# Two graph layers on 8 cores: biases inside the bank clearing, degrees computed in two places, and new orders of work on every engine

**Profiler page.** One profiled execution on the slowest core, in us unless ns is written; L12 is line 12 of the kernel. 1 busy time (PEld: TensorE's weight loads), 2 busy tenths in 40 slices (PEclk: granted clock), 3 DMA queues, 4 the chain that ended last, 5 costly groups with the idle time before them and its releaser, 6 DMA issues.

```text
span 132.9 us, 2772 instructions; the slowest of 8 cores (129.5 to 132.9 us)
## 1 busy us (share of the span) xinstructions
PE 119.5 (90%) x789; PEld 109.0 (82%) x789; DVE 92.4 (70%) x259; ACT 60.9 (46%) x127; POOL 21.9 (16%) x31
## 2 busy tenths in 40 slices
PE   4966999999789899999989999999999999999900
PEld 4854989788479889999978887788889999999900
DVE  1407040345999998767999999578999874749962
ACT  2633601539999754001053656615627434450270
POOL 4000000000000000002222000000382199800340
PEclk9998556999999999959999999999999999999985
DMA  3999999000009558600000000000000000000044
GB/s 82 158 281 271 331 292 266 22 2 2 0 16 317 145 70 308 258 2 0 0 0 5 0 2 0 0 0 7 0 0 0 5 2 0 0 5 0 0 149 170
DMA packets 7282, 10.53 MB, mean 79 GB/s; under 512 B 475, under 2 KB 3940, under 8 KB 7268
## 3 DMA queue, kind: packets, MB, share of 16 engines
q1 hardware_dynamic: 6836, 9.84, 24.8%
q10 hardware_dynamic: 432, 0.52, 2.0%
HBM read 9.31 MB, written 1.05 MB: 78 GB/s over the span
## 4 chain that ended last, share of the span: by engine, by line
PE 61%; issue 11%; DVE 10%; ACT 7%; DMA 4%; SPq 2%; DVEq 1%; POOLq 1%; POOL 1%; ACTq 0%
PE banks L267 54%; DMA bk_in<-L_gnn_bk 4%; PE banks L279 3%; ACT attn L623 2%; ACT attn L628 2%; DVE stats L949 2%; SPq L201 1%; DVE mean_var L944 1%; PE banks L323 1%; ACT big_hi L563 1%; DVE xw L1026 1%; PE banks L291 1%; DVE big_lo L798 1%; DVE xw L922 1%; DVE x L959 1%
## 5 line engine op out<-in xcount | busy, mean ns | idle before, releaser
L1256 POOL TENSOR_TENSOR rstd<-var,minus_half 128x2 f32<-128x2 f32 x12 | 8.7, 727 | 106.0 <-DVE var L953 106.0
L267 PE MATMUL banks<-two_hi,big_hi 128*128 128x258 f32 x32 | 9.4, 294 | 1.9 <-DVE big_lo L798 1.4
L563 ACT ACTIVATE two_hi<-x 128x256 fp32r<-128x256 f32 x8 | 3.3, 418 | 16.6 <-DVE x L959 16.6
L267 PE MATMUL banks<-one_hi,big_hi 128*128 128x256 f32 x32 | 9.9, 308 | 0.0
L267 PE MATMUL banks<-one_lo,big_hi 128*128 128x256 f32 x32 | 9.8, 306 | 0.0
L267 PE MATMUL banks<-one_hi,big_lo 128*128 128x256 f32 x32 | 9.7, 304 | 0.0
L267 PE MATMUL banks<-w_hi,big_hi 128*128 128x256 f32 x32 | 9.4, 295 | 0.0
L267 PE MATMUL banks<-w_hi,big_lo 128*128 128x256 f32 x32 | 9.0, 282 | 0.0
L267 PE MATMUL banks<-w_lo,big_hi 128*128 128x256 f32 x32 | 9.0, 282 | 0.0
L267 PE MATMUL banks<-two_hi,big_lo 128*128 128x258 f32 x32 | 9.0, 281 | 0.0
L267 PE MATMUL banks<-two_lo,big_hi 128*128 128x256 f32 x32 | 9.0, 281 | 0.0
(11 more groups left out here) (145 smaller groups left out, 391.5 us busy)
## 6 DMA issues: line engine op xcount, KB each, us to landing
adj_in<-adjt SPq DMA_DIRECT2D x4, 512.0 KB, 10.2
adj_in<-adj SPq DMA_DIRECT2D x2, 1024.0 KB, 6.2
x_in<-x SPq DMA_DIRECT2D x2, 512.0 KB, 12.7
out<-xw SPq DMA_DIRECT2D x4, 256.0 KB, 2.2
xw<-L_gnn_Wk SPq DMA_DIRECT2D x4, 128.0 KB, 4.3
attn<-xt SPq DMA_DIRECT2D x2, 256.0 KB, 7.0
attn<-L_gnn_W SPq DMA_DIRECT2D x1, 512.0 KB, 4.9
adj_in<-L_gnn_W SPq DMA_DIRECT2D x1, 512.0 KB, 4.7
```

The lines of the kernel that those rows point to most:

```text
L267: last = nc.tensor.matmul(to, left, right, start=(start and t == 0), stop=(stop and t == len(terms) - 1))
L563: nc.scalar.activation(dst, src, ACT.Copy, scale=scale).then_inc(signal, 1)
L1256: nc.gpsimd.tensor_tensor(rstd[n][g][:, b], var[n][g][:, b], minus_half[:, b], ALU.pow).then_inc(rstd_done[n][g], 1)
```

**Old kernel.**

| | before |
|---|---|
| median of 3 runs (lowest to highest) | 134.01 us (133.9 to 134.38) |
| the profiled execution | 134.47 us |
| span of its slowest core, core 2 | 132.9 us, mean granted TensorE clock 0.932 |
| spans of the other cores | 129.5 to 131.8 us, clock 0.945 to 0.960 |
| TensorE matmul busy | 119.5 us (90%) |
| VectorE busy | 92.4 us (70%) |
| ScalarE busy | 60.9 us (46%) |
| GpSimd busy | 21.9 us (16%) |

**Reference program.**

```python
# x: [16, 512, 256], adj: [16, 512, 512] (sparse, symmetric pattern, with a diagonal)
def layer0(X, A):                                   # attention and three hops
    Xw = X @ Wv + bv
    sj, si = Xw @ aw[:d, 0], Xw @ aw[d:, 0]
    e = leaky_relu(sj[:, None, :] + si[:, :, None] + ab[0], 0.2)
    alpha = A * exp(e)
    T = alpha / (alpha.sum(-1, keepdims=True) + 1e-12)
    H, Xk = 0, X
    for k in range(3):
        H = H + Xk @ Wk[k] + bk[k]                  # the hop biases bk
        Xk = T @ Xk
    return relu(H)

def conv(x, adj, W, b):                             # hypergraph convolution
    Hm = (adj != 0)                                 # incidence
    w = adj[:, 0, :]                                # first row of adj
    Dn = 1 / (Hm @ w)                               # degrees of the nodes (0 where not > 0)
    Be = 1 / Hm.sum(axis=1)                         # degrees of the edges
    return Dn * (Hm @ (Be * (Hm.T @ (x @ W.T)))) + b

def layer1(x, adj):
    h = layer_norm(relu(conv(x, adj, W1, b1)), gamma, beta)
    return conv(h, adj, W2, b2) + x

x = norm(x + layer0(x, adj))
x = norm(x + layer1(x, adj))
```

**Patch.**

1. The hop biases: `bk_split` gets a left half of zeros, so that one product of 512 columns both clears a bank and puts the bias in (`begin_banks`). The block of zeros and the four later products are gone. The biases are loaded first of all, and VectorE makes both parts of them (ScalarE made the high part before).
2. The constant of the scores takes products with two columns at once instead of one at a time; `ab` is loaded across all partitions and added by VectorE.
3. The node degrees are computed for graph 0 at the start of `hop_one(0)` and for graph 1 inside `hop_two(1)`, in banks of their own; before, both were computed inside `hop_two(0)`.
4. `project_y2(0)` comes before the last two blocks of the first projection, and the score products come after its first block. `project_y2(1)` comes before `project_xw(0, 1)`.
5. VectorE makes the incidence of graph 1 later (among the last node blocks of the first norm), and that of graph 0 earlier.
6. In the last norm, graph 1's last block forms a group of its own (`LAST_ALONE`), with its own store.
7. The small loads move ahead of three of the four loads of Wk[1] and Wk[0]. The orders on ScalarE, VectorE and GpSimd follow, and the hidden layer's blocks of the two graphs are interleaved in another way. `edges_of_hw` goes by node blocks on the outside.

The core of the diff (the declarations, parts of the orders and the renaming that follows from them are left out):

```diff
-        ab_in, ones_row = sb("ab_in", [1, 1]), sb("ones_row", [1, P])
-        score_const = sb("score_const", [P, 1])
+        ab_col, score_const = sb("ab_col", [P, 1]), sb("score_const", [P, 1])
...
-        bk_split = sb("bk_split", [64, D], F32R)
+        bk_split = sb("bk_split", [64, 2 * D], F32R)
...
-        bank_const = bank[0][3][:, 300:301]
+        bank_const = bank[0][3][:, 300:302]
...
-        bank_deg = bank[1][3][:, 0:NB * G * 2].rearrange("p (r g s) -> p r g s", g=G, s=2)
+        bank_deg = [b[:, 300:300 + NB * 2].rearrange("p (r s) -> p r s", s=2) for b in (bank[0][2], bank[1][3])]
...
+        PAIRS = ([slice(0, 2), slice(2, NB)], (1, 2, 6, 8), (4, 9), (5, 10))
+        LAST_ALONE = ([slice(0, 2), slice(2, 3), slice(3, NB)], (1, 2, 6, 9), (4, 7, 10), (5, 8, 11))
+        LN = [[PAIRS, PAIRS], [PAIRS, PAIRS], [PAIRS, LAST_ALONE]]
...
+            def load_wb(k, half):
+                sp.dma_start(wb_raw[:, k, half * D:(half + 1) * D], Wk[1 - half, k * P:(k + 1) * P, :]
+                             ).then_inc(wb_loaded[2 if k else half], DMA)
...
+                sp.dma_start(ab_col[:, :], across(ab)).then_inc(vec_loaded, DMA)
                 sp.dma_start(vec[0:2 * DB, :], aw.rearrange("(q p) b -> q (p b)", p=P)).then_inc(vec_loaded, DMA)
                 sp.dma_start(vec[2 * DB:3 * DB, :], bv.rearrange("(q p) -> q p", p=P)).then_inc(vec_loaded, DMA)
-                sp.dma_start(ab_in[:, :], ab.rearrange("(a b) -> a b", b=1)).then_inc(vec_loaded, DMA)
-                sp.dma_start(bk_in[:, :], bk).then_inc(bk_loaded, DMA)
...
             def store(g, first, last):
-                if g == 0:
-                    sp.wait_ge(out_done[0], last)
-                else:
-                    sp.wait_ge(out_done[1], 2)
-                    if last == NB:
-                        sp.wait_ge(last_done, 2)
+                sp.wait_ge(out_done[g], min(last, NB - g))
+                if g == 1 and last == NB:
+                    sp.wait_ge(last_done, 1)
...
-            load_wb(0)
-            load_wb(1)
+            sp.dma_start(bk_in[:, :], bk).then_inc(bk_loaded, DMA)
+            load_wb(0, 0)
             small_loads()
+            load_wb(0, 1)
+            load_wb(1, 0)
+            load_wb(1, 1)
...
             store(1, 0, 2)
-            store(1, 2, 4)
-            sp.wait_ge(stored, 4 * DMA)
+            store(1, 2, 3)
+            store(1, 3, 4)
+            sp.wait_ge(stored, 5 * DMA)
...
-            def zero_banks():
-                pe.wait_ge(ident_done, 4)
+                nc.tensor.matmul(bank_xw[r][:, D:2 * D], bk_ones[:, :], bk_split[:, D:2 * D], start=False, stop=False)
+
+            def begin_banks():
+                pe.wait_ge(constants_done, 2)
+                pe.wait_ge(bk_split_done, 2)
                 for r in range(NB):
-                    nc.tensor.matmul(bank_xw[r], zeros[:, 0:P], zeros[:, :], start=True, stop=False)
+                    nc.tensor.matmul(bank_xw[r], bk_ones[:, :], bk_split[:, :], start=True, stop=False)
...
-            def add_hop_biases():
-                pe.wait_ge(bk_split_done, 2)
-                for r in range(NB):
-                    hop_biases(r)
+            halves = vcols[:, 0:2 * DB].rearrange("p (s a) -> p a s", a=DB)
 
             def score_columns():
                 pe.wait_ge(vcols_done, 1)
-                pe.wait_ge(constants_done, 2)
-                for q in range(2 * DB):
-                    nc.tensor.matmul(bank_const, vcols[:, 2 * DB + q % DB:2 * DB + q % DB + 1].to_broadcast([P, P]),
-                                     vcols[:, q:q + 1], start=(q == 0), stop=False)
-                nc.tensor.matmul(bank_const, ones_row[:, :], ab_in[:, :], start=False, stop=True)
+                product(bank_const, [(vcols[:, 2 * DB + a:2 * DB + a + 1].to_broadcast([P, P]), halves[:, a, :])
+                                     for a in range(DB)])
                 pe.wait_ge(wvt_loaded, DMA)
-                halves = vcols[:, 0:2 * DB].rearrange("p (s a) -> p a s", a=DB)
                 for k in range(DB):
                     last = product(bank_score_w[:, k, :], [(at(wvt_raw, a, k), halves[:, a, :]) for a in range(DB)])
...
-            def hop_one(g):
+            def degrees(g):
                 if g == 0:
                     pe.wait_ge(y2_lo_done[1], NB)
                     pe.wait_ge(score_cols[1], 2)
-                    pe.wait_ge(lrelu_steps[1], 1)
+                else:
+                    pe.wait_ge(v_done[1], V_FIRST + NB - 1)
+                pe.wait_ge(inc_t_done[g], NB)
+                pe.wait_ge(w_steps[g], 2)
+                for r in range(NB):
+                    last = product(bank_deg[g][:, r, :], [(at(inc_t[g], e, r), w_col[g][:, e, :]) for e in range(NB)])
+                last.then_inc(dn_steps[g], 1)
+
+            def hop_one(g):
+                if g == 0:
+                    degrees(0)
                 for j in range(NB):
                     pe.wait_ge(al_hi_done[g], j + 1)
                     pe.wait_ge(al_lo_done[g], j + 1)
                     for r in range(NB):
                         if g == 1 and j == 0:
                             pe.wait_ge(xw_done[1], r + 1)
+                        if g == 0 and j == 0 and r == NB - 1:
+                            pe.wait_ge(lrelu_steps[1], 1)
                         a_hi, a_lo = at(al_hi[g], j, r), at(al_lo[g], j, r)
                         product(bank[g][r][:, 0:DA], [(a_hi, y2_hi[g][:, j, :])], start=(j == 0), stop=False)
...
+                    if r == NB - 1 - (g == 0):
+                        pe.wait_ge(dn_steps[g], 2)
...
-
-            def degrees():
-                pe.wait_ge(v_done[1], V_FIRST + NB - 1)
-                for g in range(G):
-                    pe.wait_ge(inc_t_done[g], NB)
-                    pe.wait_ge(w_steps[g], 2)
-                    for r in range(NB):
-                        last = product(bank_deg[:, r, g, :], [(at(inc_t[g], e, r), w_col[g][:, e, :])
-                                                              for e in range(NB)])
-                last.then_inc(dn_steps, 1)
...
+                if g == 0 and c == 0:
+                    transpose_bw()
+
+            def edges_of_hw(g, *edges):
                 pe.wait_ge(hw_done[g], NB)
-                for e, c in paired(NB, NB):
-                    if e == 0:
...
                         pe.wait_ge(hw_lo_done[g], c + 1)
...
             pe.wait_ge(ident_done, 2)
             keep_warm(8)
-            zero_banks()
+            begin_banks()
             project_first(0, 0, 1, 2, 3)
             project_first(1, 0, 1, 2, 3)
             vector_columns()
-            add_hop_biases()
-            project_first(2, 0, 1)
+            project_first(2, 0)
             score_columns()
+            project_first(2, 1)
+            project_y2(0, 0, 1, 2, 3)
             project_first(2, 2, 3)
-            project_y2(0, 0, 1, 2, 3)
-            project_xw(0, 1)
             transpose_si(0)
             project_y2(1, 0, 1, 2, 3)
+            project_xw(0, 1)
+            transpose_si(1)
             project_xw(2, 3)
-            transpose_si(1)
             hop_one(0)
             hop_one(1)
-            hop_two(0, 0, 1)
-            degrees()
-            hop_two(0, 2, 3)
-            hop_two(1, 0, 1, 2, 3)
+            hop_two(0, 0, 1, 2, 3)
+            hop_two(1, 0)
+            degrees(1)
+            hop_two(1, 1, 2, 3)
             edges_of_x(0)
...
+            hidden(0, 0, 1)
             hidden(1, 0)
             transpose_h(0, 0)
-            hidden(1, 1)
+            hidden(0, 2)
             transpose_h(0, 1)
-            hidden(1, 2)
+            transpose_h(1, 0)
+            hidden(1, 1, 2)
+            hidden(0, 3)
+            hidden(1, 3)
             transpose_h(0, 2)
-            hidden(1, 3)
+            hidden_out(0, 0)
+            hidden_out(1, 0)
+            transpose_h(1, 1)
+            hidden_out(0, 1)
+            transpose_h(1, 2)
             transpose_h(0, 3)
-            hidden_out(0, 0)
-            transpose_bw()
-            transpose_h(1, 0)
-            hidden_out(0, 1)
-            transpose_h(1, 1)
+            transpose_h(1, 3)
             hidden_out(0, 2)
-            transpose_h(1, 2)
-            hidden_out(0, 3)
-            transpose_h(1, 3)
-            hidden_out(1, 0)
             hidden_out(1, 1)
             hidden_out(1, 2)
+            hidden_out(0, 3)
             hidden_out(1, 3)
-            edges_of_hw(0)
-            edges_of_hw(1)
-            nodes_of_m2(0)
-            nodes_of_m2(1)
+            edges_of_hw(0, 0, 1, 2, 3)
+            edges_of_hw(1, 0, 1, 2, 3)
...
-            def bk_hi():
-                act.wait_ge(bk_loaded, DMA)
-                act.wait_ge(ident_done, 3)
-                copy(bk_split[0:KS, :], bk_in[:, :], bk_split_done)
 
...
                                          scale=rstd[2][g][:, c:c + 1]).then_inc(out_done[g], 1)
 
@@ -700,97 +693,96 @@
             load_table()
```

(165 more changed lines are left out.)

241 lines of the change are left out of this document (102 added, 139 removed).

**Predicted.** TensorE bounds the kernel nearly everywhere, busy 119.5 of 132.9 us. Terms sum to 3.8 us, 3.0 let through, plus 0.5 for the clock: 134.0 - 3.0 - 0.5 = 130.5 us, 8 in 10 between 126.0 and 132.8 us.

**Outcome.** New time over old: 0.963, so faster.

| | before | after |
|---|---|---|
| median | 134.19 us (133.9 to 135.03, 4 runs) | 130.69 us (129.25 to 132.26, 4 runs) |
| the profiled execution | 134.47 us | 129.62 us |
| spans of the 8 cores in it | 129.5 to 132.9 us, mean 130.9 | 125.3 to 127.8 us, mean 126.9 |

The ratio is 0.963, with a 95% interval of 0.953 to 0.973: about 5.0 us faster. It is lower than the ratio of the medians, since it leaves out executions in which one half of the chip was disturbed.

The account below looks back on a forecast made before the run.

Parts of the forecast that it names:

- The start: Projection: TensorE waits of 0.57 and 1.62 us and 0.70 us of bias products, less 1.2 us left standing; 1.7 us saved.
- the likeliest case: Clock at 12 to 20 us: still falls after the 1.2 us wait, for a slightly shorter stretch, worth 0.5 us.
- the other case: Clock at 12 to 20 us: shorter waits keep 2.4 GHz, the 8 us shrink by about 4; chance 0.4.
- The score constant: Score constant products, 2.28 us at about half clock: two columns at once leave a quarter to half; about 1.2 us saved.
- Filling the wait ahead of hop_one(0): Degrees of graph 0 fill the 1.19 us wait there: worth up to 1.2 us, taken as 0.6.
- VectorE was to push the wait elsewhere: VectorE, 15.46 of 16 us busy from 34 to 50 us, may only move the wait ahead of hop_one(0).
- The end: Kernel end: one result block instead of two, half of 0.74 us, and a smaller last store; 0.3 us saved.
- Slower: New VectorE and ScalarE orders delay alphas, clock still falls, TensorE waits 4 us more at 28 to 47 us: 135.0 us; 0.07.

Follow-up runs that it names:

- the new start alone: Kernel before with only new clearing products holding the biases, small-load order, bias split, score constant and first splits: 132.22 us against 134.64, ratio 0.984.
- the whole change but the old start: Changed kernel with zero clearing, four bias products, small-load order, first splits and score constant as before: 132.79 us, no interval.
- the new start but the old score constant: Kernel before with biases in the clearing products, made by VectorE, and new load and split orders; score constant one column at a time: 130.90 us, ratio 0.981.

**Why the prediction was right on the time and wrong on where it came from.**

The forecast was 130.5 us, in a range of 126.0 to 132.8; the median is 130.69 us. The time is right, with luck in it: two steps of the sum were wrong and made up for each other, and the ratio puts the gain at 5.0 us where 3.5 us were forecast.

**The main cause of the outcome** is that TensorE spends less time at the lower level of its clock, 1.2 GHz, once it has left it for the first time. Before, a core spent 9.4 us of the profiled execution there on average (4.3 us at 11 to 23 us, 5.1 us at 50 to 60 us); after, 3.0 us. At half the clock that is (9.4 - 3.0) / 2 = 3.2 us of the 4.0 us by which the mean span fell, 130.9 to 126.9 us. The rest is a balance of waits and products: a wait of 1.2 us ahead of hop_one(0) and those inside hop_one are gone, the slow first products last longer, and the wait in edges_of_x(0) is 1.1 us longer. Two parts of the change do it, and they were taken apart: with the new start alone the early stretch is gone on 8 of 8 cores and the kernel takes 132.22 us against 134.64; with the whole change but the old start it is back on 8 of 8 and the kernel takes 132.79 us. With the whole change but the degrees in one place, a stretch at half clock begins in the second hop of graph 0 on 7 of 8 cores, and the kernel takes 132.06 us; with the degrees split it begins there on none of 32 cores, in four different kernels. By these runs about 2.2 us of the 5.0 us come from the start, some 1.9 us from the degrees and the remaining 0.9 us from the orders; only the first has a tight interval, and the last is what is left over. The shares also depend on what else is in the kernel: added to the kernel before, the split degrees alone gave 0.9 us. By the stages, the new orders of VectorE and ScalarE save more than that in hop_one, where TensorE no longer waits for the split attention (13.0 us became 11.5 us on seven cores; with only the degrees split it is 12.6 us), and lose 1.1 us in the wait in edges_of_x(0). No run took the new orders alone, and the forecast had no term for the waits inside hop_one.

**The start was to save 1.7 us of waits and products.** Wrong. The forecast left 1.2 us of a wait standing and booked the rest of 2.9 us as gain. Measured to the third part of the projection, the changed kernel is 0.5 us later on average (11.8 us against 11.3). The clearing products now wait for the split bias and begin at 3.8 to 5.1 us instead of 3.5, and the first products behind them run at half the pace for longer: a product of 256 columns every 0.21 us, up to 9.4 to 12 us on seven cores and to 17 us on core 4, where before the pace doubled at 4.6 to 7.7 us. Core 4 after the change, timeline of TensorE:

```profile
8.20 0.41 PE L267 MATMUL banks<-wb_lo,one_hi 128*128 128x256 f32 x1
8.41 0.41 PE L267 MATMUL banks<-wb_hi,one_lo 128*128 128x256 f32 x1
...
11.04 0.55 PE L267 MATMUL banks<-wb_hi,one_hi 128*128 128x256 f32 x1 [1.57 <-ACT wb_hi L561]
```

A core of the kernel before, which had reached the full pace:

```profile
5.91 0.28 PE L267 MATMUL banks<-wb_lo,one_hi 128*128 128x256 f32 x1
6.02 0.28 PE L267 MATMUL banks<-wb_hi,one_lo 128*128 128x256 f32 x1
```

The starts are 0.21 us apart in the first and 0.11 us in the second. This pace is what ate the gain: in the changed kernel the weights of the third part are split 0.5 to 1.9 us before TensorE begins it, 1.4 us on average, and TensorE comes late without a wait. Why the pace doubles later is open. The wait for the bias is not the reason: with the new start alone the clearing products begin at 3.8 us on all cores, with no wait ahead of them, and the pace doubles at 8.8 us at the earliest.

**The clock was to fall again in the likeliest case, for 0.5 us less.** Wrong; the other case, given 0.4, came true. By the clock line the early stretch at half clock is absent on all 8 cores. The larger part of what brought it on is the idle time at 8 to 11 us (2.2 us on core 2 before). With the new start but the old score constant, which leaves all 18 small products and takes the waits and the four bias products, 7 of 8 cores kept the clock and the kernel took 130.90 us against 134.74 (2.5 us less by the ratio, 0.981); with only the new score constant, which leaves the waits and takes 6 small products, 4 of 8 lost it, those that waited longest, and the kernel took 135.54 us. The forecast let a wait of 1.2 us stand on every core, where the changed kernel has one on one core (1.6 us, core 4, whose products were then still at the slow pace); ahead of the clearing products it waits 0 to 1.3 us, before the pace has risen. The small products have a part too: in the three kernels with the old start and all 18 of them, 12 of 24 cores lost the clock only within or just behind them, after single waits of no more than 1.4 us, and with only the new score constant (12 small products) none of the four cores with such short waits did. Not told apart from the removed waits is the slow start itself: with the new start TensorE had no full pace to lose until 9 us or more. The forecast had priced these products and not asked what they do to the clock. The stretch was worth 10.2 / 2 = 5.1 us on the slowest core before and 4.3 / 2 = 2.1 us on the average core.

**The score constant was to save 1.2 us.** Right for the products, wrong for the time. From its first product to the next kind of work it took 1.2 us at full clock and 2.1 us at half clock (core 2), and 0.36 us after. But the new start takes 0.984 of the time of before with the new constant and 0.981 without, and the new constant alone took 135.54 us against 134.74. The number that is added to the constant was loaded to one partition and is now spread over 128, ahead of other loads: with this the third part of the projection begins at 11.4 us on average, without it at 11.0 us, and the way from there to hop_one(0) takes 20.2 instead of 20.6 us. Most of the 0.8 us is given back before the third part. That the load is the reason is likely from the new score constant alone, where four cores wait 1.7 to 3.0 us for it and the waits for the single number in the kernel before are 0.6 us at most, but these are single executions, and no run moved this load by itself.

**Filling the wait ahead of hop_one(0) was to be worth 0.6 us.** The wait of 1.2 us is gone on every core, as forecast: 16 of the products of the degrees, 1.7 us of work, stand in its place. What the forecast did not see is that the move also splits a run of 32 products of two columns, and that this run brought the clock down. The forecast had looked at the clock only where it followed idle time. In the second hop of graph 0 the engine was never idle, and still the clock fell. Over all runs it fell within or close behind 32 such products in a row on 44 of 48 cores.

**VectorE was to push the wait elsewhere.** Right, and dearer than allowed for. In edges_of_x(0) the wait for the split nodes grew from 0.7 to 1.8 us, and behind it six cores run at half clock for 3.4 us, another 1.7 us. Waits of TensorE on core 4 of the kernel after (us in total, times, longest):

```profile
PE banks L267 <- DVE two_lo L790: 1.8, 1, 1.8
PE banks L267 <- ACT wb_hi L561: 1.6, 1, 1.6
```

With 13 more products of 256 columns ahead of edges_of_x(0), their result unread, 0.2 us of that wait was left, and no core showed the stretch at half clock. So it follows the wait, though not on every core: cores 4 and 6 waited as long and kept the clock.

**The end was to save 0.3 us.** Not seen. From TensorE's end to the last work of VectorE and ScalarE it is 3.87 us instead of 4.10 on average, 0.23 us less; but from TensorE's end to the end of the span, with the last store, it is 7.0 us instead of 6.8. With one more store, what the shorter chain gained did not reach the end.

**Slower was given 0.07, with 4 us of new waits at 28 to 47 us.** The new waits came later, at 59 us, and were 1.1 us.

The Trainium skill, "TensorE: Matmul & The Clock Gate", section "What's actually happening", says that the throttled state is the default and that activity releases it. The trace agrees: on all cores of both kernels the clearing products of 512 columns start 0.43 us apart (the second to the third), and behind them products of 256 columns come every 0.21 us on all 8 cores after and on 3 cores before, until the pace doubles. The same page, section "Back-to-back issue gap", gives columns divided by 1.2 GHz for the lower level, and by 2.4 GHz plus 2.5 ns for the upper; for 256 columns an estimate by it is 0.213 and 0.109 us, against 0.21 and 0.11 to 0.12 us here.

**What to carry to other kernels.**

Look at the granted clock of every core before you book waits as gains: on a TensorE-bound kernel a wait of some 2 us can cost its own length and as much again, or more, in half-speed work behind it (1.8 us and then 1.7 us here, 2.2 us and then 5.1 us), and a run of 32 products of two columns did the same without any wait. Try such runs in halves, and in waits that exist. And when the metric is the slowest core, a part that helps every core can still leave the time where it is (0.9 us of time for 2.6 us of mean span, with the degrees split alone), as long as another cause picks the slowest one.

**What the runs showed of the hardware that was not expected.**

- TensorE's clock falls with no idle time. In the whole change with the degrees as before, TensorE was busy for 4.00 of 4.00 us from 42 to 46, 46 to 50 and 50 to 54 us on core 3, and the granted clock was 1.00, 0.69 and 0.50. What stood there was a run of 32 products of 2 columns. With 16 in a row it fell close behind them on 4 of 8 cores in the kernel before with only the degrees split, and in the whole change on one (core 6, at 33 us), with the old start also on one (core 6, at 36.5 us).
- In the first 5 to 17 us the granted clock of the rows reads 1.00 while the products keep half the pace (0.21 us for 256 columns). On cores 0 and 1 of the changed kernel it reads 0.949 later on while they keep the full pace (0.12 us). The spacing of the products tells the level there, the clock line does not: core 4 of the changed kernel has the highest mean clock of all, 0.988, and the longest span, 127.8 us.
- Not every wait does it. In the kernel with the new start alone three cores waited for 0.3 to 0.8 us at 16 us and kept the clock (they had also waited 0.8 to 1.2 us at 8.7 us, but before their pace had doubled); the wait of 1.8 us in edges_of_x(0) was followed by the half clock on 6 of 8 cores in the changed kernel and on 2 of 8 with the old start. No run here sets the limit.
- How long the clock stays down varies by core and execution in steps: 3.4, 6.8 or 10.2 us behind the same instructions. That spread is most of the difference between the cores of the kernel before (129.5 to 132.9 us).
